# Unread TensorE products before the table in the node stages of a gated graph network

### What does this kernel compute?

```python
for l in range(4):
    Ah = h @ Aw[l] + Ab[l]
    Bh = h @ Bw[l] + Bb[l]
    Dh = h @ Dw[l] + Db[l]
    Eh = h @ Ew[l] + Eb[l]
    Ce = e @ Cw[l] + Cb[l]
    e_new = Dh[src] + Eh[dst] + Ce
    sigma = jax.nn.sigmoid(e_new)
    num = segment_sum(sigma * Bh[src], dst)
    den = segment_sum(sigma, dst)
    h_new = Ah + num / (den + 1e-06)
    h_new = _bn(h_new, gh[l], bh[l])     # mean and variance over all nodes
    e_new = _bn(e_new, ge[l], be[l])     # over all edges
    h = h_in + relu(h_new)
    e = e_in + relu(e_new)
```

### What does the change do?

A constant `KEEP_BUSY = 24` is added. In the node stages after layers 0, 1 and 2, TensorE waits after the bias sums until VectorE has copied them out of bank 7, then multiplies 128 x 128 weights with 512 columns of weights 24 times into that bank. Nothing reads the results. Then the table's products follow as before.

```diff
@@ -31,6 +31,7 @@
 WARM = 7
+KEEP_BUSY = 24
 STORED = 4
@@ -783,6 +784,9 @@
                 pe.matmul(ps[c][:, 0:size(c)], mat(k, LAYER_MATS + 5 * layer + 3), chunk(k.h, c), start=True, stop=True).then_inc(s_a, 1)
             if not final:
                 table.biases(pe)
+                pe.wait_ge(table.s_bias, 1)
+                for _ in range(KEEP_BUSY):
+                    pe.matmul(ps[7][:, 0:CH], mat(k, 0), k.mats[:, 0:CH], start=True, stop=True)
                 table.tensor(pe)
```

### What does the profiler show before the change?

The page is one execution under the profiler, slowest core; times in us unless marked ns, Lnnn a source line. Parts: engine busy times, 40 slices in busy tenths (PEclk is TensorE's granted clock), DMA queues, the critical chain, the costliest instruction groups (busy, mean ns, idle before and its releaser), DMA issues. The chain is left out here.

```text
span 3549.3 us, 75248 instructions
## 1 busy us (share of the span) xinstructions
PE 2930.9 (83%) x19033; PEld 2422.0 (68%) x19033; DVE 2191.6 (62%) x4918; ACT 1754.3 (49%) x2930; POOL 2166.1 (61%) x2148
## 2 busy tenths in 40 slices
PE   5888888798886888887799999678888857888884
PEld 3776766344455777886588888568777846777874
DVE  6999987661123555555766666766666666666665
ACT  4777775998862222223244444433433334444443
POOL 5777776001003777775477777367777736777774
PEclk9999999899996999998899999899999978989887
DMA  3444443000004766774799999488888828878782
GB/s 124 124 120 123 121 114 89 1 0 0 9 21 136 218 209 212 216 215 127 226 324 325 326 322 325 142 273 258 267 258 261 263 92 285 260 258 262 257 262 86
DMA packets 432230, 666.67 MB, mean 188 GB/s; under 512 B 70790, under 2 KB 206152, under 8 KB 431897
## 3 DMA queue, kind: packets, MB, share of 16 engines
q1 hardware_dynamic: 338970, 420.29, 35.7%
q0 software_dynamic: 93184, 245.50, 23.7%
HBM read 533.99 MB, written 131.53 MB: 188 GB/s over the span
## 5 line engine op out<-in xcount | busy, mean ns | idle before, releaser
L878 POOL DMA_INDIRECT g_in_rows<-t,g_in_idx x1664 | 1659.5, 997 | 674.3 <-issue 468.6
L1336 ACT ACTIVATE g_in_sig<-g_in_new 128x512 f32<-128x512 f32 x416 | 262.4, 631 | 1192.6 <-DVE g_in_new L1473 1185.8
L1373 PE MATMUL g_in_new<-g_in_dst_rows,g_in_onehot_t 128*128 128x256 f32 x1664 | 545.4, 411 | 92.2 <-ACT g_in_onehot_t L1324 88.0
L1473 DVE TENSOR_TENSOR g_in_new<-g_in_new,g_in_rows 128x512 f32<-128x512 f32 x416 | 286.5, 689 | 377.1 <-DMA g_in_rows<-t,g_in_idx 339.9
L1494 POOL DMA_INDIRECT e_in_rows<-t,all_src x416 | 423.8, 1019 | 128.0 <-issue 125.6
L952 PE MATMUL g_in_sum<-g_in_onehot,g_in_sig 128*128 128x64 f32 x3328 | 448.6, 279 | 0.0
L952 PE MATMUL g_in_sum<-g_in_onehot,g_in_gated 128*128 128x64 f32 x3328 | 428.9, 273 | 4.9 <-DVE gated_in_acc L979 4.9
L1376 PEld LDWEIGHTS g_in_new<-all_mats,g_in_e 128*128 128x128 f32 x2496 | 404.8, 204 | 38.9
L952 PEld LDWEIGHTS g_in_sum<-g_in_onehot,g_in_gated 128*128 128x128 f32 x3328 | 416.9, 197 | 5.3 <-DVE g_in_gated L1477 4.9
L952 PEld LDWEIGHTS g_in_sum<-g_in_onehot,g_in_sig 128*128 128x128 f32 x3328 | 413.9, 196 | 0.0
L1376 PE MATMUL g_in_new<-all_mats,g_in_e 128*128 128x128 f32 x2496 | 404.7, 288 | 0.0
(11 more groups left out here) (241 smaller groups left out, 4536.8 us busy)
## 6 DMA issues: line engine op xcount, KB each, us to landing
g_in_new_in<-new SPq DMA_DIRECT2D x416, 256.0 KB
new<-g_in_new_t SPq DMA_DIRECT2D x312, 256.0 KB
g_in_e_in<-in_attr_t SPq DMA_DIRECT2D x208, 256.0 KB
g_in_e_in<-e SPq DMA_DIRECT2D x208, 256.0 KB
e_in_attr<-in_attr SPq DMA_DIRECT2D x104, 256.0 KB
g_in_rows<-t,g_in_idx POOLq DMA_INDIRECT x1664
g_in_dst_rows<-t_dst SPq DMA_DIRECT2D x832, 32.0 KB
e<-g_in_e SPq DMA_DIRECT2D x104, 256.0 KB
```

Source lines behind the costliest of these rows:

```text
L878: pool.indirect_dma_start(out=rows[:, u, q, :], out_offset=None, in_=table, in_offset=bass.IndirectOffsetOnAxis(ap=idx[:, u * T + q:u * T ...
L1336: act.activation(sig[:, j.two], new[:, j.two], ACT.Sigmoid).then_inc(s_sig, 1)
L1373: pe.matmul(ps_new[j.two][:, 2 * n * P:2 * (n + 1) * P], onehot_t[:, j.two, n * P:(n + 1) * P], dst_rows[:, j.slot, :], start=True, stop=F ...
L1473: dve.tensor_tensor(new[:, j.two], edge_terms, rows[:, u, :, 0:P], ALU.add).then_inc(s_new, 1)
```

### How fast was the old version?

| | |
|---|---|
| median of 3 runs | 3542.74 us (3541.03 to 3549.64) |
| the profiled execution: its time | 3551.53 us |
| the profiled execution: its span | 3549.3 us |
| TensorE matmul busy | 2930.9 us (83%) |
| TensorE weight load busy | 2422.0 us (68%) |
| VectorE busy | 2191.6 us (62%) |
| ScalarE busy | 1754.3 us (49%) |
| GpSimd busy | 2166.1 us (61%) |
| mean granted TensorE clock | 0.93 |

### What was expected?

The prediction took the node stages to be bound by a dependency chain, not a busy engine. Products of 23.2 us and warm tables of 16.2 us added 19.8, 19.9 and 18.9 us, together 58.6 us: 3601 us, range 3593 to 3611 us.

### Faster or slower?

Change in run time: +1.6%.

| | before | after |
|---|---|---|
| median | 3546.19 us of 4 runs (3541.03 to 3551.06) | 3599.74 us of 4 runs (3592.39 to 3606.69) |
| ratio, 95% interval | | 1.016 (1.0145 to 1.0175) |
| profiled execution: its time, its span | 3551.53, 3549.3 us | 3592.39, 3590.7 us |
| stretch from bias copy to next edge stage, three node stages | 25.26, 25.68, 26.22 us | 45.89, 45.18, 45.33 us |

The medians differ by 53.6 us; the ratio's interval stands for 51 to 62 us. The last row of the table is read from the timelines: from the start of VectorE's bias copy (`table.spread`) to its first copy of gather indices in the next edge stage. It grew by 20.63, 19.50 and 19.11 us, 59.2 us together.

A forecast was written before the change was run, and what follows sets the result against it.

The forecast's parts named there:

- the node stage is a chain, and TensorE's idle time right before the table hides only 0.98 us: Node stages after layers 0, 1, 2: no overlap between stages; of the products' time only 0.98 us is hidden.
- 24 products cost 20.8 us at full clock plus a cold start, 23.2 us in all: Between bias copy and table: 48 records at 0.433 us make 20.8 us; with the cold start, 23.2 us is taken.
- a warm table takes 16.2 us, and so saves about 3 us each: Table after the products: starts at full clock, 50 records take 16.2 us in place of 18.59, 18.51 and 19.56 us.
- nothing comes back in the edges: Edge stages after the tables: warmth doesn't last, since TensorE idles 13.89 us before their first product; stores follow as before.
- 58.6 us were summed: Total added over the three node stages: +19.8, +19.9 and +18.9 us, with the tables' saving already counted.

### Why was the prediction right?

**Main cause.** The 24 unread products stand on TensorE between the bias copy and the table, and nothing but the table can lead on to the next edge stage. Each of the three node stages waits for them nearly in full. The 23.26, 23.21 and 23.36 us that the products took made the stretch from bias copy to next edges 20.63, 19.50 and 19.11 us longer, 59.2 us of trace behind a measured 53.6 us (3546.19 to 3599.74 us, ratio 1.016). That it is the place and not the work is shown by a run in which the same 24 products came ahead of the bias sums, in TensorE's idle time: ratio 1.0002 (0.9991 to 1.0012). With half of the products in the changed place, the kernel lost about half, 25 us.

**Claim: the node stage is a chain, and TensorE's idle time right before the table hides only 0.98 us.** It held. The products began 0.05 us after the copy's end (1688.96 to 1689.01). The wait alone, with no product, gave ratio 1.0004 (0.9992 to 1.0016) and delayed the table by 0.09 us.

**Claim: 24 products cost 20.8 us at full clock plus a cold start, 23.2 us in all.** The trace has 23.21 to 23.36 us. The cold start in this sum was chosen between two rows of the kernel before, about 1.7 us lost by its seven own-term products (7.21 us in the third node stage, 5.55 us at granted clock 1.00 in the second) and up to 3 us lost by the table. Placed behind the own-term products, where the clock was already 1.00, they took 20.82 us: the difference of 2.4 us is the cold start. Halving the number left 12.8 to 13.1 us and gave 3569.49 us, ratio 1.007, which fits a price of 0.86 us a product.

**Claim: a warm table takes 16.2 us, and so saves about 3 us each.** The warm table took 16.43 us in all three stages. The saving was 2.16, 2.08 and 3.13 us against the cold 18.59, 18.51 and 19.56 us, so "about 3 us" was too much for two of three. It isn't a gain of the change either: the products in front paid the 2.4 us of cold start. The half clock was moved from the table to them. Nor is all of it the price of the cold clock in the kernel before. There the table's fifth tile had to wait for VectorE's first bias addition, which began 3.53 us after the table did, so a warm table in the old place would by an estimate have taken about 18 us; the rest of the saving came because `h` was complete and VectorE free when the late table began. For the sum this made no difference, as the table did start late. The Trainium skill, in "TensorE: Matmul & The Clock Gate", section "What's actually happening", puts it that "the default state is throttled, and activity releases the throttle". The traces agree: after 25.40 us of idle the granted clock averaged 0.59 over the first 6 us of the products and was 1.00 afterwards, that is, 1.2 GHz giving way to 2.4 GHz.

**Claim: nothing comes back in the edges.** It held. In the third edge stage the first products still came after 13.86 us of idle and took 1.09 us for four records, as before. Even a warm start is worth little in the edges: seven products put right at the head of the edge stages, in a kernel without the change, did make those first products faster, the first of the three edge stages became 1.4 us shorter in the trace, and the time was not better, ratio 1.0012 (1.0 to 1.0025).

**The size.** 58.6 us were summed, 59.2 us are in the traces, and 53.6 us lie between the medians, inside an interval of 51 to 62 us. That the predicted 3601 us is within 2 us of the measured 3599.74 us is partly luck: the sum was 5.0 us above the difference of the medians, and it was added to 3542.74 us, while the kernel before now has a median of 3546.19 us. The pair of profiled spans differs by only 41.4 us. Of the 17.8 us missing there, 9.5 us lie ahead of the first product that the change added (first bias copy at 1688.40 us in place of 1697.94), where nothing was changed. The other 8.3 us are in the edge stretches, 0.2, 4.0 and 4.1 us shorter. In the traces of four other kernels whose edge stages are the same (the one before, the 24 products early, 12 products, the wait alone) the second of them varies by 5.5 us and the third by 9.3 us, so differences of 4 us from trace to trace are common; the third lies within that range, the second 4.0 us below the lowest. It is probably scatter, but what makes it was not found.

### What carries over to other kernels?

An engine's idle time is free only until its next needed operand is ready, so work meant to keep TensorE's clock up has to end before that moment. Here the same 24 products cost nothing measurable ahead of the bias sums and 54 us behind them. Before adding such work, price both sides from rows: the cold start made each table 2 to 3 us longer, and 24 products took 23 us. Then look at what else would hold the warmed work back: here VectorE's first bias addition, 3.53 us after the table's start, would by the estimate above have left less than 1 us of gain in two stages of three. Products that run cold themselves only move the loss. And TensorE time is worth something only where TensorE sets the pace: a warm start gained 1.4 us in the edge stage in which TensorE never idles, and nothing that the traces can show in the two in which it is busy for 82%.

### What did the runs show of the hardware?

The granted clock often didn't outlast short gaps. After 21 us of uninterrupted products at 1.00, idle times of 4.81, 7.38 and 5.82 us before the table each brought back cold tables of 18.76, 18.52 and 19.46 us (16.43 us when warm), and in the kernel with products in the edge stages 5.12 us of idle after a table made 14 records take 8.88 us (20.82 us for 48 at 1.00 would be 6.1 us for 14). The length of the gap alone didn't decide: in the edge stages 2.17 us of idle were followed by a clock of 0.55, while in the kernel before 2.94 us of idle, at the start of its third edge stage, left it at 1.00. So filling most of a 26 us gap was worth as little as filling none of it. Reads of weights and writes to an unread bank for 20.8 us beside the work of VectorE, ScalarE and GpSimd left the other engines as fast as before: from TensorE's first own-term product to the bias copy the first stage took 33.22 us (1663.21 to 1696.43) beside 33.19 us without them (1664.75 to 1697.94), and the other two stages agree as closely.
